# The first batch by halves of its tokens, and two weight splits of GpSimd moved behind its y

### What does this kernel compute?

```python
def _L0_attn_ref(x, w_qkv, w_swiglu, w_out):
    qkv = _rms(x) @ w_qkv.T
    q, k, v = jnp.split(qkv, 3, axis=-1)
    q = _rms(q)
    k = _rms(k)
    w = jnp.exp(k)
    kv_cum = jnp.cumsum(w * v, axis=1)
    w_cum = jnp.cumsum(w, axis=1)
    y = jax.nn.sigmoid(q) * (kv_cum / (w_cum + 1e-06))
    uv = y @ w_swiglu.T
    u, g = jnp.split(uv, 2, axis=-1)
    return x + u * jax.nn.silu(g) @ w_out.T
...
mod = (_silu(L0_c) @ L0_wmod).reshape(L0_c.shape[0], 6, 1, -1)
h = _layernorm(x, axis=-1) * (1 + ca) + sa
x = x + ga * _L0_attn_ref(h, L0_attn_w_qkv, L0_attn_w_swiglu, L0_attn_w_out)
h = _layernorm(x, axis=-1) * (1 + cb) + sb
x = x + gb * _L0_ffn_ref(h, L0_ffn_w_gate, L0_ffn_w_up, L0_ffn_w_down)
```

### What does the change do?

For batch 0 the stages from A to the sums over tokens go by halves of its tokens: each half is turned into a bank of its own, split, multiplied, and its k is squared, scaled and put through exp and the product with v by itself; the scale of q stays one operation for both halves. On TensorE the two extra products that came ahead of A (`keep_clock`) are gone, and the product for the modulation rows is divided, one part ahead of A and one behind. On GpSimd the low parts of chunks 5 and 6, which stood ahead of batch 0's y, now stand behind it; on ScalarE their high parts too. The statistics of batch 2 (`ln1_stats(at(2))`) go on VectorE from before batch 0's sums to behind its y, and both tiles' squares of batch 1's h go on ScalarE behind `kv_first`.

```diff
@@ GpSimd: order around the first batch @@
             pool.wait_ge(h_done, TPB)
-            split(3, 4)
+            split(3)
             ln1_scale(1)
             rms_scale(at(0))
-            split(5)
-            qk_scale_first(1, rk_ready)
-            split(6)
-            qk_scale_first(0, rqk_ready)
+            k_scale_first(0)
+            split(4)
+            k_scale_first(1)
+            q_scale_first()
             kv_first()
             rms_scale(at(1))
+            pool.wait_ge(y_ready, 1)
+            split(5, 6)
+            qk_scale(1)
             ln1_scale(2)
-            pool.wait_ge(y_ready, 1)
-            split(7)
-            qk_scale(1)
-            split(8)
+            split(7, 8)
             pool.wait_ge(ww_sum, 2)
             split(9, 10)
             low(s_step(0, 0), 0)
@@ ScalarE: new pieces, and the order @@
+            def hT_hi_first(t):
+
+                se.wait_ge((hT_half, hT_ps)[t], 1)
+                se.activation(hT_hi[:, :, t * P:(t + 1) * P], by_feat(first_hT[t])[:, :, 0:P],
+                              ACT.Copy).then_inc((hThi_half, hThi_ready)[t], 1)
...
+            def exp_first(t):
+
+                se.wait_ge((rk_half, rk_ready)[t], 1)
+                se.activation(tok[:, 0, t, D:2 * D], up_ps[t][:, D:2 * D], ACT.Exp,
+                              scale=rqk[:, t, 1:2]).then_inc(w_ready, 1)
...
             rep_part(0)
-            split(1, 2, 3, 4)
-            hT_hi_part(at(0))
+            split(1, 2)
+            hT_hi_first(0)
+            hT_hi_first(1)
+            split(3)
             rep_part(1)
+            split(4)
             h_squares(at(0))
+            qk_square_first(0, 1, 0)
+            qk_square_first(0, 0, 0)
             rows_part(0)
-            split(5)
-            qk_squares(at(0), 0, 0)
-            split(6)
-            h_squares(at(1), [0])
-            qk_squares(at(0), 1, 1, (1, 0))
+            exp_first(0)
+            qk_square_first(1, 1, 1)
             hT_hi_part(at(1))
-            exp_first()
+            qk_square_first(1, 0, 2)
+            exp_first(1)
             ww_hi_first()
             tanh_q_first()
-            h_squares(at(1), [1])
             kv_first()
+            h_squares(at(1))
             rms_prep_second()
             rows_part(1)
+            split(5)
             qk_part(at(1), 0, 0)
-            split(7)
+            split(6)
             yT_hi_first()
             v_out_part(at(1), 0, 0)
             qk_part(at(1), 1, 1)
             v_out_part(at(1), 1, 1)
+            split(7)
+            exp_part(at(1))
+            tanh_s(0, 0)
             split(8)
-            tanh_s(0, 0)
-            exp_part(at(1))
@@ VectorE: the order (hT_lo_first, wv_first and k_arg_first now take one half of the tokens each) @@
             ln1_h(at(0), rows1)
-            split(1, 2)
-            hT_lo_part(at(0))
+            split(1)
+            hT_lo_first(0)
+            split(2)
+            hT_lo_first(1)
             ln1_stats(at(1))
             rms_prep(at(0))
+            k_arg_first(0)
             ln1_h(at(1), rows2)
-            ln1_bn(at(2))
-            qk_args_first()
-            ln1_var(at(2))
+            k_arg_first(1)
+            wv_first(0)
             hT_lo_part(at(1))
-            wv_first()
+            q_arg_first()
+            wv_first(1)
             ww_lo_first()
+            ve.wait_ge(v_out, TPB)
+            ve.sem_inc(wv_ready, TPB)
             ww_sum_part(at(0))
             y_first()
             yT_lo_first()
             gate_sign()
+            ln1_stats(at(2))
             qk_args(at(1))
@@ TensorE @@
+            def A_first(t):
+
+                pe.wait_ge(h_done, t + 1)
+                for f in range(KD):
+                    last = pe.transpose(by_feat(first_hT[t])[:, f, 0:P], hx[:, 0, t, f * P:(f + 1) * P], ident[:, :])
+                last.then_inc((hT_half, hT_ps)[t], 1)
...
             def Q(B, t, bk, freed=None):
 
                 b = B[0]
-                if t == 0:
+                if isinstance(b, int) and b == 0:
+                    pe.wait_ge((hThi_half, hThi_ready)[t], 1)
+                    pe.wait_ge((hTlo_half, hTlo_ready)[t], 1)
+                elif t == 0:
...
                     for f in range(KD):
+                        if isinstance(b, int) and b == 0 and t == 0:
+                            wait_weights(pe, QKV0 + f * 3 * D + c0 + wd)
...
-            keep_clock(acc_d, 2)
-            A(at(0))
             pe.wait_ge(silu_ready, 1)
-            all_rows(0, acc_o, wrow)
-            wait_weights(pe, MIX0)
+            rows_of(acc_o, wrow, 0)
+            A_first(0)
+            A_first(1)
+            rows_of(acc_o, wrow, 1).then_inc(mod_ps, 1)
             pe.wait_ge(rep_ready, 4)
             Q(at(0), 0, 0)
             Q(at(0), 1, 1)
```

More of the change, by code:

```diff
@@ L184, in adaln_kernel @@
         first_ps = [acc_d, mps[1]]
+        first_hT = [mps[0], acc_d]
         gate_raw = mps[0][:, 0:GATE_CH * NBATCH]
@@ L218, in adaln_kernel @@
         yT_half = sem("yT_half")
+        hT_half = sem("hT_half")
+        hThi_half = sem("hThi_half")
+        hTlo_half = sem("hTlo_half")
+        rk_half = sem("rk_half")
         yThi_half = sem("yThi_half")
@@ L562, in qk_scale, with k_scale_first, q_scale_first @@
             def qk_scale(b):
-                pool.wait_ge(arg_ready, 2 * (b + 1))
+                pool.wait_ge(arg_ready, 2 * (b + 1) + 1)
                 inv_sqrt(rqk[:, :, :].rearrange("p t s -> p (t s)"), qk_arg[:, :, :].rearrange("p t s -> p (t s)"),
                          2 * TPB, rqk_ready)
-            def qk_scale_first(s, ready):
-                pool.wait_ge(arg_ready, 2 - s)
-                inv_sqrt(rqk[:, :, s], qk_arg[:, :, s], TPB, ready)
+            def k_scale_first(t):
+                pool.wait_ge(arg_ready, t + 1)
+                inv_sqrt(rqk[:, t, 1:2], qk_arg[:, t, 1:2], 1, (rk_half, rk_ready)[t])
+            def q_scale_first():
+                pool.wait_ge(arg_ready, 3)
+                inv_sqrt(rqk[:, :, 0], qk_arg[:, :, 0], TPB, rqk_ready)
             def kv_first():
@@ L748, in h_squares @@
                         se.wait_ge(hsq_ready, TPB * b)
-                        se.wait_ge(sq_done, TPB * (t + 1))
+                        se.wait_ge(sq_done, 2 * TPB)
                     else:
@@ L768, in v_out_part, with qk_square_first @@
                               scale=r1[:, B[2], t:t + 1]).then_inc(v_out, 1)
+            def qk_square_first(t, s, after):
+                se.wait_ge(qk_ps, t + 1)
+                se.wait_ge(hsq_ready, TPB)
+                se.wait_ge(sq_done, after)
+                se.activation(junk[:, s, :], up_ps[t][:, s * D:(s + 1) * D], ACT.Square,
+                              accum_out=qk_sq[:, t, s:s + 1]).then_inc(sq_done, 1)
             def qk_squares(B, t, bk, order=(0, 1)):
@@ L779, in qk_squares @@
                         se.wait_ge(sq_done, 2 * TPB * b + s + 1)
-                        if isinstance(b, int) and b == 0 and s == 0:
-                            se.wait_ge(hsq_ready, TPB + 1)
                     se.activation(junk[:, s, :], up_ps[bk][:, s * D:(s + 1) * D], ACT.Square,
@@ L1135, in rms_prep, with hT_lo_first @@
                 ve.tensor_scalar(ems[:, p, :, 1], ms[:, p, :], EPS_RMS, None, ALU.mult).then_inc(ems_ready, 1)
+            def hT_lo_first(t):
+                cols = slice(t * P, (t + 1) * P)
+                ve.wait_ge((hThi_half, hThi_ready)[t], 1)
+                ve.tensor_tensor(hT_lo[:, :, cols], by_feat(first_hT[t])[:, :, 0:P], hT_hi[:, :, cols].bitcast(F32),
+                                 ALU.subtract).then_inc((hTlo_half, hTlo_ready)[t], 1)
             def hT_lo_part(B):
@@ L1149, in qk_args, with wv_first, k_arg_first, q_arg_first @@
                                             in1=ems[:, p, :, s], op0=ALU.mult, op1=ALU.add).then_inc(arg_ready, 1)
-            def wv_first():
+            def wv_first(t):
                 ve.wait_ge(r1_ready, 1)
[L1154 to L1162, removed]
-                ve.wait_ge(ems_ready, 2)
[L1165 to L1168, removed]
+                ve.wait_ge(w_ready, t + 1)
+                ve.wait_ge(v_ps, t + 1)
+                ve.scalar_tensor_tensor(out=tok[:, 0, t, 2 * D:3 * D], in0=gt_ps[t][:, 0:D], scalar=r1[:, 0, t:t + 1],
+                                        in1=tok[:, 0, t, D:2 * D], op0=ALU.mult, op1=ALU.mult).then_inc(v_out, 1)
+            def k_arg_first(t):
+                ve.wait_ge(ems_ready, 2)
+                ve.wait_ge(sq_done, (1, 3)[t])
+                ve.scalar_tensor_tensor(out=qk_arg[:, t, 1:2], in0=qk_sq[:, t, 1:2], scalar=1.0 / D,
+                                        in1=ems[:, 0, t, 1:2], op0=ALU.mult, op1=ALU.add).then_inc(arg_ready, 1)
+            def q_arg_first():
+                ve.wait_ge(sq_done, 4)
+                ve.scalar_tensor_tensor(out=qk_arg[:, :, 0], in0=qk_sq[:, :, 0], scalar=4.0 / D,
```

(13 more changed lines are left out.)

### What does the profiler show before the change?

The page is one execution under the profiler, slowest core; times in us unless marked ns, Lnnn a source line. Parts: engine busy times, 40 slices in busy tenths (PEclk is TensorE's granted clock), DMA queues, the critical chain, the costliest instruction groups (busy, mean ns, idle before and its releaser), DMA issues.

```text
span 645.8 us, 14256 instructions
## 1 busy us (share of the span) xinstructions
PE 638.3 (99%) x5117; PEld 620.0 (96%) x5117; DVE 529.4 (82%) x944; ACT 297.1 (46%) x684; POOL 305.5 (47%) x263
## 2 busy tenths in 40 slices
PE   9999999999999999999999999999999999999997
PEld 6789999999999999999999999999999999999997
DVE  6798889788788888879788788888879888587465
ACT  6766644353534535354353534435354353533222
POOL 5685854444445444354454444444445444434320
PEclk9999999999999999999999999999999999999999
DMA  8454023242312424132242313324132142213100
GB/s 324 158 153 132 2 66 99 74 123 69 86 57 70 111 73 119 37 87 73 73 122 73 92 46 73 106 73 122 38 99 57 57 106 57 61 31 73 43 24 19
DMA packets 48703, 54.26 MB, mean 84 GB/s; under 512 B 5568, under 2 KB 29952, under 8 KB 48672
## 3 DMA queue, kind: packets, MB, share of 16 engines
q1 hardware_dynamic: 48672, 53.88, 29.1%
HBM read 39.34 MB, written 14.52 MB: 83 GB/s over the span
## 4 chain that ended last, share of the span: by engine, by line
PE 92%; DVE 4%; POOL 2%; issue 1%; ACT 1%; DVEq 0%; ACTq 0%; POOLq 0%
PE bank L1494 17%; PE bank L1495 17%; PE bank L1496 17%; PE bank L1519 9%; PE bank L1520 9%; PE bank L1521 9%; PE bank L1597 3%; PE bank L1599 3%; PE bank L1598 3%; POOL a_lo L551 1%; PE bank L1714 1%; PE bank L1709 1%; PE bank L1719 1%; PE bank L1628 1%; POOL w_lo L345 1%
## 5 line engine op out<-in xcount | busy, mean ns | idle before, releaser
L551 POOL TENSOR_TENSOR a_lo<-act,a_hi 128x512 fp32r<-128x512 f32 x123 | 165.0, 1342 | 230.4 <-ACT a_hi L725 226.6
L725 ACT ACTIVATE a_hi<-act 128x512 fp32r<-128x512 f32 x127 | 80.1, 631 | 214.5 <-DVE act L1055 214.5
L1494 PE MATMUL bank<-yT_hi,w_hi 128*128 128x256 f32 x512 | 143.7, 281 | 1.5 <-DVE yT_lo L1195 1.1
L1495 PE MATMUL bank<-h2T_lo,w_hi 128*128 128x256 f32 x512 | 143.4, 280 | 0.0
L1496 PE MATMUL bank<-h2T_hi,w_lo 128*128 128x256 f32 x512 | 143.1, 280 | 0.0
L1494 PE MATMUL bank<-h2T_hi,w_hi 128*128 128x256 f32 x512 | 143.0, 279 | 0.0
L1495 PE MATMUL bank<-yT_lo,w_hi 128*128 128x256 f32 x512 | 143.0, 279 | 0.0
L1496 PE MATMUL bank<-yT_hi,w_lo 128*128 128x256 f32 x512 | 142.8, 279 | 0.0
L1519 PE MATMUL bank<-w_hi,a_hi 128*128 128x256 f32 x496 | 139.4, 281 | 0.3 <-POOL a_lo L551 0.2
L1520 PE MATMUL bank<-w_lo,a_hi 128*128 128x256 f32 x496 | 139.5, 281 | 0.0
L1521 PE MATMUL bank<-w_hi,a_lo 128*128 128x256 f32 x496 | 139.4, 281 | 0.0
(11 more groups left out here) (161 smaller groups left out, 1078.7 us busy)
## 6 DMA issues: line engine op xcount, KB each, us to landing
rows<-mod_rows SPq DMA_DIRECT2D x30, 256.0 KB, 3.8
stage<-weights SPq DMA_DIRECT2D x27, 256.0 KB, 5.0
h_blocks_dram<-stage SPq DMA_DIRECT2D x104, 64.0 KB, 1.9
stage<-h_blocks_dram SPq DMA_DIRECT2D x26, 256.0 KB, 3.2
hx<-x SPq DMA_DIRECT2D x16, 256.0 KB, 4.0
x_again<-x SPq DMA_DIRECT2D x16, 256.0 KB, 3.8
out<-x SPq DMA_DIRECT2D x15, 256.0 KB, 2.1
y_blocks_dram<-stage SPq DMA_DIRECT2D x52, 64.0 KB, 1.8
```

What stands on the lines that cost most here:

```text
L551: pool.tensor_tensor(a_lo[:, s, :], act[:, s % NACT, :], a_hi[:, s, :].bitcast(F32), ALU.subtract).then_inc(alo_ready, 1)
L725: se.activation(a_hi[:, s, :], act[:, s % NACT, :], ACT.Copy).then_inc(ahi_ready, 1)
L1494: pe.matmul(out, w_hi[:, c:c + P], hi, start=k == 0, stop=False)
L1495: pe.matmul(out, w_hi[:, c:c + P], lo, start=False, stop=False)
```

### How long did it take before?

| what | value |
|---|---|
| time, median of 3 runs | 647.88 us (647.66 to 648.04) |
| the profiled execution: its span | 645.8 us |
| PE busy | 638.3 us, 99% of the span |
| VectorE (DVE) busy | 529.4 us, 82% |
| GpSimd (POOL) busy | 305.5 us, 47% |
| ScalarE (ACT) busy | 297.1 us, 46% |
| chain that ended last | PE 92%, DVE 4%, POOL 2%, issue 1%, ACT 1% |

### What happened to the run time?

The kernel now needs 0.85% more time.

The changed kernel took 653.24 us (median of 4 runs, 652.18 to 655.00) against 647.96 us of the kernel before (4 runs, 647.66 to 648.13): ratio 1.0085, 95% interval 1.0057 to 1.0112, so it is slower. Its four runs fall in two groups, 652.2 us at a mean granted clock of 0.997 and 654.3 and 655.0 us at 0.994. The profile is of a run of the first group: 652.18 us with a span of 650.4 us, against 645.8 us before. That is 4.6 us.

A forecast was written before the change was run, and what follows sets the result against it. It took TensorE as the bound up to batch 0's sums, GpSimd's queue behind y, then TensorE from 45.46 us. Terms 2.6 - 1.8 + 0.4 - 0.2 gave 1.0 us later, kept to the end: 648.9 us, range 647.4 to 650.2.

The forecast's parts named there:

- the sign of the sum: End of GpSimd's low parts: 2.6 - 1.8 + 0.4 - 0.2 from y = 1.0 us later, so slower.
- the two more splits, 2.6 us: GpSimd's queue behind batch 0's y gets two more splits, about 1.3 us each, 2.6 in all.
- 1.8 us of idle time there: GpSimd behind y: idle 1.42 us ahead of chunks 9 and 10 plus some 0.4 earlier takes up 1.8 us.
- The statistics of batch 2 ahead of batch 1's arguments, and ScalarE later: VectorE's statistics and ScalarE's later high parts of y bring part of GpSimd's idle time back as waiting, 0.4 us.
- In front the change was to win 0.2 us: Up to batch 0's y: TensorE loses two extra products, 0.46 us, mostly eaten by batch 1's later h; gain about 0.2 us.
- The way to the other side: First half's exp and product with v so early that y comes 1.5 us sooner, GpSimd absorbs two splits; about 647.2 us.

### Why was the prediction wrong?

I predicted 648.9 us with a range of 647.4 to 650.2 us and most of the chance within 0.2% of before, and 653.24 us were measured, 0.85% more than before. Only the sign of the sum was right. The forecast had the end of GpSimd's low parts, behind which all is TensorE, 1.0 us later; measured were 4.64 us there (the last low part of GpSimd at 48.66 instead of 44.02 us).

The main cause of the measured outcome is what the change puts behind y of batch 0 on two engines at once: two more splits on GpSimd and the statistics of batch 2 on VectorE. Together they make the sum of batch 1 late, for which both T of batch 1 on TensorE and GpSimd's next splits wait. The stretch from y to the last low part took 22.26 us instead of 18.79 us, 3.47 of the 4.64 us. The other 1.17 us is y of batch 0 being late.

The runs take the 3.47 us apart. With nothing but filler products ahead of T of batch 1, so that TensorE's clock held, the stretch was 21.45 us: 0.81 us is the half clock, 2.66 us the rest. With the statistics alone put back behind the arguments of batch 1's scales it was 20.56 us, and the kernel took 650.57 instead of 653.24 us. With the two splits put back in front of y it was 19.71 us. So, against 21.45 us, the splits are worth 1.74 us and the statistics 0.89 us, 2.63 us together. These are single profiles, and the kernel with the splits put back also had GpSimd's scale of batch 2 behind chunk 8 and ScalarE's high parts in front. What comes last is also not the same in all: in the changed kernel it is the sum of batch 1, with the statistics put back it is GpSimd's queue.

The timelines show the same 2.6 us as a path from y to the end of batch 1's sum, which took 9.30 us instead of 6.68. Batch 1's arguments came 3.86 us behind y instead of 2.63 (1.23 us more); from there to the product with v it was 1.90 instead of 2.26 us (0.36 less); the product and the sum, beside two splits, took 3.54 instead of 1.79 us from start to end (1.75 more).

Point by point:

- Behind y the forecast put the end on GpSimd's queue and let the two more splits, 2.6 us, take up 1.8 us of idle time there. This is the step that failed. The 1.42 us of idle time ahead of chunks 9 and 10 was a wait for batch 1's sum, and the 0.38 us earlier a wait for batch 1's arguments; neither was free room. In the kernel before, the chain between y and the low parts lay on ScalarE's and VectorE's work for that sum. In the changed kernel the two waits were 1.00 and 0.63 us, 1.63 us in all: of the 1.8 us only some 0.2 us were taken up. The forecast's own terms behind y, 2.6 - 1.8 + 0.4, give 1.2 us; measured were 2.66 us at full clock. With the statistics put back the queue does set the end, as the forecast had it, and still no 1.8 us are absorbed: GpSimd waited 0.65 us for batch 2's variance, and then four splits ran without a gap, 5.95 us for four, beside VectorE's work. In the kernel before they took 1.27 and 1.29 us for chunks 7 and 8 and 2.99 us for two.
- The statistics of batch 2 ahead of batch 1's arguments, and ScalarE later, were put at 0.4 us. Mis-sized: 0.89 us. They held VectorE's queue for 1.69 us (28.57 to 30.26 us) and not 1.2 us. They had a second effect that the sum left out. Later arguments moved the products with v and their sum onto the time of GpSimd's splits. There they took 3.51 us (1.86 and 1.65 us), where the kernel before had 1.75 us (1.06 and 0.69 us); with the statistics alone moved back they took 1.51 us (0.82 and 0.69 us). These read two tiles of SBUF. An operation with one operand in PSUM was not stretched: the product of tanh and gate at 38.12 us, begun in the middle of a split, took 0.68 us. The Trainium skill ("SBUF — State Buffer", section "Who interferes with whom") says that a VectorE instruction with two SBUF inputs contends with a GpSimd instruction that reads SBUF. The trace agrees, in both kinds. GpSimd loses too: on the mean of the four above a split took 1.49 us instead of 1.29. Which of the two engines started first mattered: in three profiles the sum began 0.10 us ahead of a split and took its plain 0.69 us.
- TensorE was taken as having nothing to lose ahead of the last low part, and its clock was not in the sum. T of batch 1 came 3.76 us late, TensorE stood idle for 3.1 us, and the granted clock was 0.50 from 39 to 42 us behind it. That is the 0.81 us above. It varies: in the kernel with chunk 4 moved, the clock was low for longer behind the same wait, and the stretch was 23.28 us.
- In front the change was to win 0.2 us. Wrong in sign: y's first half ended 1.17 us later. Of this 0.47 us lies ahead of A of batch 0, where its h is turned (9.65 instead of 9.18 us). Part of it is the first weights, whose high part started at 6.78 instead of 6.19 us in the profiled run; how much of it the change itself makes was not isolated. The other 0.69 us lies between A and the sums, 11.48 instead of 10.79 us. Its cause is one split: GpSimd's low part of chunk 4 ran beside VectorE's second pass over h of batch 1, which took 1.91 instead of 0.88 us. With that split moved behind the scales the way from A to the sums was 10.62 us, in both kernels that had it there. TensorE alone was the wrong place to look for the bound: it had two gaps now, 0.63 and 0.64 us, where before it had none from 1.4 to 25 us. The way to the other side, y 1.5 us sooner, did not come; its 647.2 us does not follow from its terms either, as 1.5 us less with the splits absorbed would be about 646.4 us.
- The median lies 1.1 us above the profiled run, and these gaps are the likely cause. In the changed kernel, and in the runs with the statistics moved alone and with the filler ahead of T alone, 7 of 14 runs fell in an upper group, 1.8 to 2.8 us over the others of the same kernel and with a mean clock about 0.003 lower. In a profile of that group the granted clock was 0.50 from 21 to 24 us, which costs 1.6 us up to y. With the gaps filled by extra products, or one filled and the other closed by moving chunk 4, none of 11 runs did. These 11 were taken later and on another chip than the experiments with an upper group, which leaves the chip as a rival; against it, the kernel before kept a clock of 0.999 or 1.000 in all 19 runs beside them, on both chips. With the splits put back alone, all four runs had a mean clock of 0.996 or 0.997, and the profile shows the fall in front. The changed kernel had dropped a pair of such products ahead of A.

What stays open: the last of the kernels, with the statistics and chunk 4 moved and one gap filled, is still 2.34 us over the kernel before (650.38 against 648.04 us). The stretch behind y has 1.9 us of it (20.68 against 18.79 us) and y itself is 1.3 us later, with a start of the run that itself varies. These are numbers of one profile each, and the splits and these two moves were not undone together, so that the rest is the splits' is argued, not shown. Open is also how much the clock and the contention would cost without each other, and why y's gain from moving chunk 4 does not reach the end in full.

### What carries over to other kernels?

Idle time of an engine is room for more work only if what ends the wait does not move; here 1.42 us of it hung on the very chain that the same change made later. When an operation is moved, look at what will run beside it: two GpSimd splits, 2.9 us in their own queue, made three VectorE operations 2.0 us longer than they were without a split beside them (3.51 against 1.51 us). And count a gap in TensorE's work twice, once for itself and once for the clock behind it; with two extra products of 0.23 us each in each gap of 0.6 us the way from A to the sums stayed the same (11.49 against 11.48 us), and no run fell in an upper group some 2 us higher.

### What did the runs show of the hardware that was not expected?

With two gaps of only 0.6 us, 5 us apart, about half of the runs (7 of 14) fell in the group with the lower clock; in a profile of that group the second gap ended at 18.21 us and the clock fell to 0.50 at 21 us. How long it stays down varies too: 3.1 us of idle time were followed by half clock from 38.7 to 42.0 us in the changed kernel and from 36.2 to 43.0 us in the kernel with chunk 4 moved, there still inside the idle time, which ended at 37.18 us.

The opening products for the modulation rows, eight of 512 columns in the same code, took from 3.67 us to 4.83 us from profile to profile. In the slow ones the first followed each other at half pace (0.85 instead of 0.43 us apart) although the granted clock of that stretch is recorded as 1.00 (two profiles, 4.65 and 4.83 us); these two are also those with the half clock at 21 to 24 us. What links the two was not tested.
